# Row masks ahead of row scores, one norm instruction, low parts on VectorE, and contexts turned back as they get ready

## The chip, the cores and the metric

The kernel runs on one core of one Trainium2 chip. The metric is the device time of one execution in microseconds (us); the median of three runs is 2575.02. Engines are named as in the profile: PE is TensorE's matmul, PEld its weight load, DVE is VectorE, ACT is ScalarE, POOL is GpSimd, SP is SyncE.

## The reference

Six layers on x of shape (2, 1024, 256), float32, one after the other. The change touches the second (an attention of 16 heads with 16 elements each, rotary embedding and a causal mask) and the entry of the third (a feed-forward).

```python
x = x + 0.5 * _L0_ffn_ref(_layernorm(x), ...)
x = x + _L0_attn_ref(_layernorm(x), Wq, Wk, Wv, Wo)
x = x + 0.5 * _L0_ffn_ref(_layernorm(x), ...)
x = x + 0.5 * _L1_ffn_ref(x, W1, B1, W2, B2, LN_G, LN_B)   # six blocks
x = x + _L1_attn_ref(_layernorm(x), ...)
x = x + 0.5 * _L1_ffn_ref(x, ...)                            # six blocks

def _L0_attn_ref(h, Wq, Wk, Wv, Wo):          # B, S, H = 2, 1024, 256; nh = 16, hd = 16
    q, k, v = proj(Wq), proj(Wk), proj(Wv)    # h @ W.T, split into heads
    q, k = _apply_rope(q, cos, sin), _apply_rope(k, cos, sin)
    scores = einsum('bhqd,bhkd->bhqk', q, k) / sqrt(hd) + causal      # -inf above the diagonal
    ctx = einsum('bhqk,bhkd->bhqd', softmax(scores), v)
    return ctx.reshape(B, S, H) @ Wo.T
```

## The kernel before

Matmuls are made exact by splitting a float32 operand into a high part (rounded to fp32r) and a low part (the difference), and by adding three products: low by high, high by low, high by high.

The first attention (`pe_attend_a0`, `act_attend_a0`, `dve_attend_a0`) works in 8 groups of 4 heads; groups 0 to 3 are batch 0, groups 4 to 7 batch 1. The queries and keys of a group lie in one of four places (`QK`): `q_xb` and `k_xb` for groups 0 and 4, `xT` for 1, 3, 5 and 7, `q_own` and `k_own` for 2 and 6. Two heads are stacked in the partitions (`a`, 64 rows each), and there are two pairs (`p`). An order written out by hand, `PLAN`, made by `plan_a0` and walked by each engine (`run_a0`), sets the order of all words:

- U (`rows`, L1462, and `rows` on DVE, L1640): a block of scores by row, on PE, of which DVE takes the row maximum (L1651). Ten steps of four, `ROW_STEPS`. Four of the ten steps are diagonal with one block, two hold two blocks ("together"). In a diagonal one, two mask products (`causal`, L1416) are added, 64 columns each.
- J, N: the maxima of a group are joined, turned by PE, split in two parts, and taken by DMA into two more rows of the queries (SP and POOL issue them).
- T (`tiles`, L1494): scores by column, with masks in diagonal steps; ACT takes the exponential (L1585). Twelve steps a group, `TILE_STEPS`.
- A (`weighted`, L1512): the weighted sum of the values, with one row of ones for the sum of weights.
- X, C: ACT copies a half context out (L1595), PE turns it (`turn_context`, L1535), and DVE norms it (`normalise`, L1665): a reciprocal (L1671) and four products (L1676), one for each of four tiles.
- E (`turn_back`, L1543): PE turns the normed context of 512 tokens and 128 of its columns back; ACT takes its high part (L1610), DVE the low one (L1685). Four of them for a batch: k = 0 needs the first two groups of a batch, k = 1 the other two.
- O (`output`, L1551): the output product of 256 tokens; DVE adds it to x (L1692). Four for a batch.
- Y, R, H: the layer norm of the first tokens for the next feed-forward phase (`dve_early_norm`), its turning, and the high parts of that phase's first weights on ACT (`entry_high`, L668). Y 1 to 4 are small operations on 128x8 elements (L507 to L519), with three Newton steps; Y 5 and Y 6 apply the norm (L533).

U, N, C, E, O and R share a ring of three PSUM banks (`RING`, `ring`, L1408): PE may begin an item once DVE has freed the one three places before it. All engines take their words strictly in the order of `PLAN`. E and O are appended to it by `context` (L1343) with the delay that `late` gives in T steps; what is due after the last step comes at the end, in order.

The low parts of the next phase's first weights are made by POOL (`entry_low`, L677, called at L1845): four subtractions of 128x1024, once ACT has the high parts. The second attention's end does the same on POOL for the last phase.

Of the kernel before, what the change touches and what calls it, by code (L numbers as in the profile page):

```python
# [56 lines left out]
def build(nc, a):  # L57
# [4 lines left out]
    with ctx:  # L62
# [1223 lines left out]
        def plan_a0():  # L1286
# [36 lines left out]
            for j in range(beside, T_GROUP + AHEAD):  # L1323
# [3 lines left out]
                     4: [("Y", 4), ("H", 2)], 5: [("Y", 5), ("H", 3)], 6: [("R", 0, 0), ("R", 0, 1)],  # L1327
                     8: [("Y", 6)], 10: [("R", 1, 0), ("R", 1, 1)]}

# [13 lines left out]
            def context():  # L1343
                _, g, qc = lagging.pop(0)
                todo.append(("C", g, qc))
                i, b = (tile - 1) // 4 if tile < 2 * last_t else steps, g // GROUP
                for n in range(4 if qc and g % GROUP == GROUP - 1 else 0):
                    late.setdefault(i + 1 + n // 2, []).append(("E", b, n // 2, n % 2))
                    late.setdefault(i + 3 + n // 2, []).append(("O", b, n))

# [56 lines left out]
        def pe_attend_a0(pe):  # L1407
# [54 lines left out]
            def rows(g, u, p, a):  # L1462
# [11 lines left out]

                def masks(n):
                    for part in range(2 if diagonal else 0):
                        last = causal(a, dst[:, (n + 1) * width - PART:(n + 1) * width], 0, part,
                                      n == 0 and part == 0 if together else None)
                    return last

                if together:
                    for n in range(len(blocks)):
                        masks(n)
                for n, (qt, kc) in enumerate(blocks):
                    last = nc.tensor.matmul(dst[:, n * width:(n + 1) * width],  # L1485
                                            QK[g % 4][0][stack, p, qt * PART:(qt + 1) * PART],
                                            QK[g % 4][1][stack, p, kc * CHUNK:kc * CHUNK + width],
                                            start=not together, stop=together or not diagonal,
                                            skip_group_check=together)
                if diagonal and not together:  # L1490
                    last = masks(0)
                last.then_inc(ring_ready, 1)
# [50 lines left out]
            def turn_back(b, k, half):  # L1543
                dst = ring(("E", b, k, half))
                pe.wait_ge(ring_free, RING.index(("C", GROUP * b + GROUP - 1, 1)) + 1)
                for t in range(TPC):
# [4 lines left out]
            def output(b, r):  # L1551
                dst = ring(("O", b, r))
                pe.wait_ge(ring_free, RING.index(("E", b, 1, 1)) + 1)
                pe.wait_ge(a_low, 4)
# [84 lines left out]
        def dve_attend_a0(dve):  # L1639
# [25 lines left out]
            def normalise(g, qc):  # L1665
# [8 lines left out]
                at = g % GROUP * GROUP * HD0  # L1674
                for t in range(TPC):
                    last = nc.vector.tensor_tensor(  # L1676
                        ctx_n[:, TPC * qc + t, at:at + GROUP * HD0].rearrange("p (h d) -> p h d", h=GROUP),
                        src[:, t, :, 0:HD0], rec[:, t, :].unsqueeze(2).broadcast_to([PART, GROUP, HD0]), ALU.mult)
                last.then_inc(ring_free, 1)

# [31 lines left out]
            def piece(n, term):  # L1712
# [7 lines left out]
                if term and n < U_FROM:  # L1720
                    if n >= 2:
# [5 lines left out]
            dve.wait_ge(att_tab, 16)  # L1727
            run_a0(dict(Y=begin_next, R=low_early, S=lambda: dve_take(dve, p, at), P=piece, L=lambda k: norm[k](),
                        G=lambda: dve_low_input(dve, at[1], at[2]), U=rows, J=join_maxima, N=low_maxima, C=normalise, E=low_context, O=output))
# [79 lines left out]
        def _(pool):  # L1809
# [12 lines left out]
            for k in range(PHASES):  # L1822
# [17 lines left out]
                if k == 3:  # L1840
                    for c in range(EARLY):
                        pool.wait_ge(xn_early, EARLY + c + 1)
                        pool_residual(pool, c)
                if p.pre and k > 0:
                    entry_low(pool, nc.gpsimd, p, range(4))  # L1845
# [131 lines left out]
```

## Time and profile before

| | us |
|---|---|
| median of 3 runs (2574.69 to 2577.55) | 2575.02 |
| profiled execution | 2567.72 |
| its span | 2565.6 |
| PE busy in the span | 2497.0 (97%) |
| DVE busy | 1824.1 (71%) |
| ACT busy | 1390.6 (54%) |
| POOL busy | 412.9 (16%) |

The profile is of one execution, which lies 7.3 us under the median of the others. A busy PE is modelled: it counts a matmul's way through the array too, so a share near 100% can still hold waiting. Three views are used: busy time by stretch, a line's own view (count, shortest, median and longest duration, what its engine waited for), and the timeline in order of time.

### The profile page before, as it was taken

The page shows a single profiled execution, that of the slowest core. Times are in us where ns is not written, and L with a number is a line of the kernel's source. Part 1 is how long each engine was busy: PE and PEld are TensorE (multiplying, and loading weights), DVE is VectorE, ACT ScalarE, POOL GpSimd, SP SyncE. Part 2 cuts the span into 40 slices and gives each one's busy share as a digit, 9 for nine tenths or more (in the row PEclk, how much of TensorE's full clock was granted, in tenths as well). Part 3 has the DMA queues.
Part 4 walks back from the last instruction along what each step waited for, and adds up shares of the span by engine and source line. Part 5 has one row for each costly group of instructions (what it writes and reads, how often), then busy time and mean ns, then how long its engine had stood idle before and what let it go on. Part 6 is the DMA issues. An engine that isn't in the chain of part 4 may idle for free. (4 is left out here: it accounts for less than half of the span.)

```text
span 2565.6 us, 49366 instructions
## 1 busy us (share of the span) xinstructions
PE 2497.0 (97%) x16752; PEld 2097.8 (82%) x16752; DVE 1824.1 (71%) x3962; ACT 1390.6 (54%) x2455; POOL 412.9 (16%) x333
## 2 busy tenths in 40 slices
PE   7999998999999999999999999999999999999999
PEld 6865554888888888888888888888877888888888
DVE  6778886576767767777777777777776677677673
ACT  5425656555555555546555555565555555555553
POOL 0031001002212212310101001011001122122120
PEclk9999999999999999999999999999999999999999
DMA  4064440000000000000000000000000000000000
GB/s 167 17 148 68 61 75 2 34 34 0 34 33 1 33 33 0 21 21 1 22 2 21 21 1 21 1 21 21 0 33 5 30 34 33 1 33 33 0 6 27
DMA packets 19645, 73.79 MB, mean 29 GB/s; under 512 B 3857, under 2 KB 8721, under 8 KB 16145
## 3 DMA queue, kind: packets, MB, share of 16 engines
q1 hardware_dynamic: 18448, 71.65, 9.7%
q8 instruction: 73, 1.20, 0.2%
q14 instruction: 100, 0.81, 0.1%
q0 software_dynamic: 1024, 0.13, 0.0%
HBM read 61.02 MB, written 10.49 MB: 28 GB/s over the span
## 5 line engine op out<-in xcount | busy, mean ns | idle before, releaser
L391 PEld LDWEIGHTS ps<-w,hid 128*128 128x128 f32 x5376 | 699.2, 190 | 57.7 <-DVE rb L472 13.7
L391 PE MATMUL ps<-w,hid 128*128 128x256 f32 x5376 | 719.7, 283 | 2.0 <-DVE rb L472 1.5
L356 PE MATMUL ps<-xT,w 128*128 (+1 forms) x2688 | 703.6, 397 | 2.8 <-ACT xT L417 2.8
L556 DVE TENSOR_TENSOR hid<-gel,hid 128x512 fp32r<-128x512 f32 x448 | 402.4, 908 | 334.5 <-ACT hid L432 326.2
L426 ACT ACTIVATE gel<-ps,b 128x512 f32<-128x512 f32 x448 | 307.2, 686 | 549.9 <-issue 542.1
L356 PEld LDWEIGHTS ps<-xT,w 128*128 128x128 f32 x2688 | 478.2, 190 | 81.5 <-issue 3.2
L432 ACT ACTIVATE hid<-gel 128x512 fp32r<-128x512 f32 x448 | 272.6, 621 | 0.0
L941 PE MATMUL ps<-pT,v_sb 128*128 128x512 f32 (+3 forms) x1152 | 262.2, 358 | 2.8 <-DVE pT L1065 2.8
L915 PE MATMUL ps<-k_sb,q_sb 128*128 128x512 f32 (+3 forms) x1152 | 251.5, 351 | 0.6 <-DVE q_sb L1083 0.5
L1054 DVE TENSOR_REDUCE negmax<-ps 128x1 f32<-128x128 f32 (+7 forms) x256 | 192.3, 752 | 75.9 <-PE ps L918 74.7
L1015 ACT ACTIVATE pT<-ps 128x512 fp32r<-128x512 f32 (+3 forms) x384 | 179.0, 489 | 103.6 <-PE ps L928 103.3
L653 POOL TENSOR_TENSOR xb<-xn,rows 128x1024 f32 (+1 forms) x40 | 107.1, 2677 | 738.8 <-DVE xn L533 738.8
L1065 DVE TENSOR_TENSOR pT<-ps,pT 128x512 fp32r<-128x512 f32 (+3 forms) x384 | 205.8, 550 | 24.6 <-ACT pT L1015 22.6
L915 PEld LDWEIGHTS ps<-k_sb,q_sb 128*128 128x128 f32 x1152 | 192.7, 190 | 26.0 <-DVE q_sb L1083 1.2
L1651 DVE TENSOR_REDUCE nmx<-ps 128x1 f32<-128x512 f32 (+3 forms) x320 | 184.3, 631 | 38.6 <-PE ps L1485 24.7
L941 PEld LDWEIGHTS ps<-pT,v_sb 128*128 128x128 f32 x1152 | 183.9, 190 | 27.3 <-issue 7.3
L548 DVE TENSOR_TENSOR xT<-xTf,xT 128x1024 fp32r<-128x1024 f32 (+1 forms) x60 | 128.2, 2136 | 66.6 <-ACT xT L417 66.6
L1007 ACT ACTIVATE p_hi<-ps,negmax 128x640 f32<-128x640 f32 (+3 forms) x128 | 122.4, 957 | 89.5 <-DVE negmax L1054 87.0
L958 PE MATMUL ps<-xT,w_kvq 128*128 (+1 forms) x576 | 154.6, 408 | 12.0 <-ACT p_hi L1007 5.7
L958 PEld LDWEIGHTS ps<-xT,w_kvq 128*128 128x128 f32 x576 | 102.7, 189 | 37.1 <-issue 13.0
L1098 DVE SCALAR_TENSOR_TENSOR x<-ps,rowinv,x 128x256 f32 (+1 forms) x256 | 111.5, 477 | 26.2 <-PE ps L983 26.2
L983 PE MATMUL ps<-w_o,ctxT 128*128 128x256 f32 x768 | 123.1, 296 | 2.4 <-DVE ctxT L1073 1.4
(149 smaller groups left out, 2886.9 us busy)
## 6 DMA issues: line engine op xcount, KB each, us to landing
wraw<-in_wffn SPq DMA_DIRECT2D x12, 2048.0 KB, 7.4
wraw<-in_w_a SPq DMA_DIRECT2D x8, 1280.0 KB, 5.6
qk_dram<-rope_hl SPq DMA_DIRECT2D x16, 512.0 KB, 3.1
xT<-qk_dram SPq DMA_DIRECT2D x48, 128.0 KB, 5.5
x<-in_x SPq DMA_DIRECT2D x4, 512.0 KB, 7.9
xb<-in_wffn SPq DMA_DIRECT2D x2, 1024.0 KB, 6.9
rot<-in_rot SPq DMA_DIRECT2D x1, 2048.0 KB, 15.6
xb<-in_wffn SPq DMA_DIRECT2D x1, 2048.0 KB, 14.8
```

The source lines that it names most:

```text
L356: last = nc.tensor.matmul(ps[:, HPS + j % 4, :], w[par][:, wp, 0, k * HIDDEN + j * PART:k * HIDDEN + (j + 1) * PART], xT[:, xp, k, bass.ds ...
L391: last = nc.tensor.matmul(y_ps[:, t, :], hid[:, hp, j % 4, t * PART:(t + 1) * PART], w[par][:, wp, 1, j * DIM:(j + 1) * DIM], start=j == 0 ...
L426: nc.scalar.activation(gel[:, j % 4, :], ps[:, HPS + j % 4, :], ACT.Gelu, bias=b1[:, bass.ds((p.tab + blk) * HT + j, 1)]).then_inc(gelu_do ...
L432: nc.scalar.activation(hid[:, 0, j % 4, :], gel[:, j % 4, :], ACT.Copy).then_inc(round_done, 1)
L556: nc.vector.tensor_tensor(hid[:, 1, j % 4, :], gel[:, j % 4, :], hid[:, 0, j % 4, :].bitcast(f32), ALU.subtract).then_inc(low_done, 1)
L915: last = nc.tensor.matmul(dst, q_sb[:, h % 2, qp, q], k_sb[:, kp, k], start=x3 == 0, stop=x3 == 2 and not diagonal)
L941: last = nc.tensor.matmul(ps[:, AV_PS, cols], v_sb[:, vp, kt, :], pT[:, pp, m % PT_SLOTS, cols], start=kt == 0 and n == 0, stop=kt == 3 + ...
L958: last = nc.tensor.matmul(ps[:, projection_bank(which, half, i1, h), :], a1_piece(wp, which, h, k), xT[:, xp, k, bass.ds(b * SEQ + half * ...
L1015: nc.scalar.activation(pT[:, 0, m % PT_SLOTS, q0 * PART:], ps[:, T_BANKS[m % 2], q0 * PART:], ACT.Copy).then_inc(pt_high, 1)
L1054: nc.vector.tensor_reduce(negmax[:, h % 2, qt:qt + 1], score_view(qt), AX.X, ALU.max, negate=True).then_inc(max_ready, 1)
L1065: nc.vector.tensor_tensor(pT[:, 1, m % PT_SLOTS, q0 * PART:], ps[:, T_BANKS[m % 2], q0 * PART:], pT[:, 0, m % PT_SLOTS, q0 * PART:].bitcas ...
L1651: nc.vector.tensor_reduce(to, of, AX.X, ALU.max, negate=True).then_inc(ring_free, 1)
```

## The change

Five edits in the first attention:

- In `rows` on PE, the two masks of a diagonal block come ahead of the score in all diagonal steps; up to now only in the steps with two blocks.
- `normalise` makes one product over four tiles in place of four.
- `late` in `context`: a turn-back of k = 0 comes after the second group of a batch, for each half as its context is there, k = 1 after the fourth, and each output two or three steps after. Their waits in `turn_back` and `output` name the items that they need in place of the last of the batch. In the order that results, the turn-backs and outputs of batch 0 stand one to a step from step 1.7 to 4.5 (group.step) in place of two to a step from 4.2 to 4.5; of batch 1, turn-backs in 5.7, 6.3 and 7.6 and two outputs in 7.8 and 7.9 come out of the eight items at the end, and one turn-back and two outputs stay there.
- A new word, Z: the low parts of the next phase's first weights on DVE, one quarter in each of four steps of the last group. POOL no longer makes them for this phase (it still does for the last one).
- In `begin`, the second application of the early norm (Y 6) and its turning (R 1) come one step earlier.

```diff
@@ plan_a0
-                     8: [("Y", 6)], 10: [("R", 1, 0), ("R", 1, 1)]}
+                     7: [("Y", 6), ("Z", 0)], 8: [("Z", 1)], 9: [("R", 1, 0), ("R", 1, 1), ("Z", 2)],
+                     10: [("Z", 3)]}
...
-                for n in range(4 if qc and g % GROUP == GROUP - 1 else 0):
-                    late.setdefault(i + 1 + n // 2, []).append(("E", b, n // 2, n % 2))
-                    late.setdefault(i + 3 + n // 2, []).append(("O", b, n))
+                if g % GROUP == 1:
+                    late.setdefault(i + 2, []).append(("E", b, 0, qc))
+                if g % GROUP == GROUP - 1:
+                    late.setdefault(i + 1, []).append(("E", b, 1, qc))
+                    late.setdefault(i + 3, []).append(("O", b, 2 * qc))
+                    late.setdefault(i + 4, []).append(("O", b, 2 * qc + 1))
@@ rows on PE
-                def masks(n):
-                    for part in range(2 if diagonal else 0):
-                        last = causal(a, dst[:, (n + 1) * width - PART:(n + 1) * width], 0, part,
-                                      n == 0 and part == 0 if together else None)
-                    return last
-
-                if together:
-                    for n in range(len(blocks)):
-                        masks(n)
+                for n in range(len(blocks) if diagonal else 0):
+                    for part in range(2):
+                        causal(a, dst[:, (n + 1) * width - PART:(n + 1) * width], 0, part, n == 0 and part == 0)
                 for n, (qt, kc) in enumerate(blocks):
                     last = nc.tensor.matmul(dst[:, n * width:(n + 1) * width],
...
-                                            start=not together, stop=together or not diagonal,
-                                            skip_group_check=together)
-                if diagonal and not together:
-                    last = masks(0)
+                                            start=not diagonal, stop=n == len(blocks) - 1,
+                                            skip_group_check=diagonal)
                 last.then_inc(ring_ready, 1)
@@ turn_back, output
-                pe.wait_ge(ring_free, RING.index(("C", GROUP * b + GROUP - 1, 1)) + 1)
+                pe.wait_ge(ring_free, RING.index(("C", GROUP * b + 2 * k + 1, half)) + 1)
...
-                pe.wait_ge(ring_free, RING.index(("E", b, 1, 1)) + 1)
+                pe.wait_ge(ring_free, RING.index(("E", b, 1, r // 2)) + 1)
@@ normalise
-                for t in range(TPC):
-                    last = nc.vector.tensor_tensor(
-                        ctx_n[:, TPC * qc + t, at:at + GROUP * HD0].rearrange("p (h d) -> p h d", h=GROUP),
-                        src[:, t, :, 0:HD0], rec[:, t, :].unsqueeze(2).broadcast_to([PART, GROUP, HD0]), ALU.mult)
-                last.then_inc(ring_free, 1)
+                nc.vector.tensor_tensor(
+                    ctx_n[:, TPC * qc:TPC * qc + TPC, at:at + GROUP * HD0].rearrange("p t (h d) -> p t h d", h=GROUP),
+                    src[:, :, :, 0:HD0], rec[:].unsqueeze(3).broadcast_to([PART, TPC, GROUP, HD0]), ALU.mult)\
+                    .then_inc(ring_free, 1)
@@ run_a0 on DVE, POOL's walk
+            run_a0(dict(Z=lambda q: entry_low(dve, nc.vector, phase(1), (q,)), ...
...
-                if p.pre and k > 0:
+                if p.pre and k > 1:
                     entry_low(pool, nc.gpsimd, p, range(4))
```

## Rows read from the trace of the kernel before

**Rows 1.** Busy time by stretch: us, then PE, PEld, DVE, ACT, POOL.
```profile
380.00:400.00 20.00, 19.96 (x232) 10.36 (x235) 16.81 (x33) 13.90 (x21) 2.06 (x4) 1.00 0.02 3
```
**Rows 2.** Line L1504, groups 4, 5, 6: ns min/median/max, first to last start.
```profile
L1504 PEld LDWEIGHTS ps<-q_xb,k_xb x48: 182/186/188, 318.3 to 355.0; 50*128 50x128 f32 x48
...
L1504 PEld LDWEIGHTS ps<-xT x48: 182/186/188, 357.0 to 384.2; 50*128 50x128 f32 x48
...
L1504 PEld LDWEIGHTS ps<-q_own,k_own x48: 182/186/188, 386.2 to 413.1; 50*128 50x128 f32 x48
```
**Rows 3.** Line L1651, DVE idle before it until a mask: us, times.
```profile
  PE ps L1416: 13.0, 27
```
**Rows 4.** Line L680, the weights' low parts: ns min/median/max, first to last start.
```profile
L680 DVE TENSOR_TENSOR w<-xb,w x4: 1208/1212/1216, 10.3 to 16.6; 128x1024 fp32r<-128x1024 f32 x4
L680 POOL TENSOR_TENSOR w<-xb,w x4: 2341/2356/2373, 420.1 to 427.0; 128x1024 fp32r<-128x1024 f32 x4
```
**Rows 5.** Timeline of the last group: start us, us, engine, line, operation, idle before.
```profile
420.06 9.32 POOL L680 TENSOR_TENSOR w<-xb,w 128x1024 fp32r<-128x1024 f32 x4 [7.85 <-ACT w L674]
...
422.49 2.28 DVE L517 SCALAR_TENSOR_TENSOR nt<-nt,var 128x8 f32<-128x8 f32 x1
...
429.64 0.17 DVE L519 SCALAR_TENSOR_TENSOR rstd<-nt,rstd 128x8 f32<-128x8 f32 x1
...
431.97 1.94 PE L1570 MATMUL ps<-ident,xn 128*128 128x128 f32 x8 [4.45 <-DVE xn L533]
```
**Rows 6.** Busy time by stretch; behind POOL stands PE's granted clock.
```profile
414.50:427.50 13.00, 11.10 (x124) 5.16 (x120) 7.84 (x9) 12.64 (x19) 7.44 (x4) 1.00 0.00 1
...
430.47:440.71 10.24, 8.74 (x48) 3.97 (x52) 4.81 (x15) 4.67 (x7) 0.00 (x0) 0.50 0.00 0
440.71:450.17 9.46, 7.63 (x76) 3.06 (x76) 1.29 (x2) 6.93 (x10) 0.00 (x0) 1.00 0.01 2
450.17:456.83 6.66, 2.79 (x21) 2.13 (x20) 3.45 (x9) 2.77 (x5) 0.00 (x0) 1.00 0.83 315
457.77:461.19 3.42, 3.42 (x19) 3.42 (x18) 0.69 (x1) 0.00 (x0) 0.00 (x0) 0.50 0.00 0
```
**Rows 7.** Timeline of the tail, from the last context's norm to the last outputs.
```profile
451.94 0.61 DVE L1676 TENSOR_TENSOR ctx_n<-ps,rec 128x64 f32<-128x64 f32 x4
...
454.75 0.66 PE L1547 MATMUL ps<-ident,ctx_n 128*128 128x128 f32 x4 [0.54 <-DVE ctxT L1685]
455.44 0.60 ACT L1610 ACTIVATE ctxT<-ps 128x512 fp32r<-128x512 f32 x1 [0.49 <-PE ps L1547]
...
456.86 7.47 PE L1560 MATMUL ps<-w_o,ctxT 128*128 128x256 f32 x48 [1.46 <-DVE ctxT L1685]
```
**Rows 8.** Busy time of line L1547 alone, turn-backs of batch 0: us, PE, PEld.
```profile
325.48:343.82 18.34, 2.40 (x16) 1.70 (x16) 1.00 0.19 23
```
**Rows 9.** Timeline, the first two outputs of batch 0.
```profile
333.94 3.13 PE L1560 MATMUL ps<-w_o,ctxT 128*128 128x256 f32 x24
```
**Rows 10.** Lines L1676 and L1692 on DVE; who waited for L1676 (us, times).
```profile
L1676 DVE TENSOR_TENSOR ctx_n<-ps,rec x64: 211/215/227, 217.7 to 452.3; 128x64 f32<-128x64 f32 x64
...
  PEld ps L1485: 3.8, 6
...
L1692 DVE TENSOR_TENSOR x<-ps,x x8: 690/692/693, 335.7 to 464.4; 128x512 f32<-128x512 f32 x8
```
**Rows 11.** Timeline: row scores (L1485) ahead of masks (L1416), then masks ahead.
```profile
400.54 0.45 PE L1485 MATMUL ps<-xT 48*128 48x384 f32 x2
...
400.82 0.24 PE L1416 MATMUL ps<-steps_b 64*128 64x64 bf16 x4
...
406.28 0.31 PE L1416 MATMUL ps<-steps_b 64*128 64x64 bf16 x6
...
406.41 0.30 PE L1485 MATMUL ps<-xT 48*128 48x128 f32 x1
...
406.49 0.41 PE L1485 MATMUL ps<-xT 48*128 48x128 f32 x3
```

More of the change, by code:

```diff
@@ L1727, in dve_attend_a0 @@
             dve.wait_ge(att_tab, 16)
-            run_a0(dict(Y=begin_next, R=low_early, S=lambda: dve_take(dve, p, at), P=piece, L=lambda k: norm[k](),
+            run_a0(dict(Z=lambda q: entry_low(dve, nc.vector, phase(1), (q,)), Y=begin_next, R=low_early, S=lambda: dve_take(dve, p, at), P=piece, L=lambda k: norm[k](),
                         G=lambda: dve_low_input(dve, at[1], at[2]), U=rows, J=join_maxima, N=low_maxima, C=normalise, E=low_context, O=output))
```

## The prediction, made before the change was run

> **What bounds the kernel now.** I read the views in four steps. The busy time by stretch comes first: the change touches only the first attention, about 157 to 464 us of a 2565.6 us span, and the entry of the next feed-forward phase. In its steady part TensorE (PE) counts as busy 19.96 of 20 us and VectorE (DVE) 16.81 [rows 1]. Then the score line L1504, by tensor: group 4 starts at 318.3, group 5 at 357.0, group 6 at 386.2, so a usual group takes 29.2 us and group 4, which turns back and writes out batch 0, takes 38.7, 9.5 more [rows 2]. Then what the row maxima wait for: where a mask is the last product of a row score, DVE stood idle for it 13.0 us in all, 27 times [rows 3]. So PE and DVE hand a ring of three banks to and fro, and a little shorter hand-over is worth little. Last the timeline of the final group, where the large losses lie: a stall near 430 us, behind POOL's work on the weights, a half clock after it, and a chain of single steps from 451 to 464 us, in which one engine at a time works [rows 4 to 7].
>
> **Low parts from POOL to DVE.** Four subtractions of 128x1024 leave POOL, where one takes 2.356 us; the same shape took 1.212 us on DVE at the kernel's start [rows 4]. What they cost now stands in the timeline: POOL works from 420.06 for 9.32 us, and in that time a DVE operation on 128x8 elements, usually 0.17 us, takes 2.28 us and ends within 0.1 us of the end of a POOL subtraction. The Newton steps of the early norm are such operations; so the normalised rows come late, and PE waits 4.45 us until 431.97 to transpose them [rows 5]. Without POOL at work the steps take nine times about 0.2 us, and the rows are ready near 424, over 3 us before PE asks: this stall goes. On DVE the new work is 4 x 1.21 = 4.84 us, behind the early norm and in steps 7 to 10 of the last group, where DVE is busy 1.29 of 9.46 us [rows 6]. Queued behind a quarter on DVE are the low parts of two transposes and one output addition. None has PE at its heels: the next user of a bank comes three ring items later. So I cost the four at nothing; without that cover they cost at most 4.84 us. Behind them on POOL stands only residual work of the feed-forward phase. No DMA is moved; SP's load of the weights after next waits for the last weighted sum and comes earlier with it.
>
> After the stall the clock is granted at half (1.2 of 2.4 GHz) for 10.24 us, in which PE is busy 8.74 [rows 6]. At the full clock that work is half as long, 4.4 us; but in the 13 us before the stall ScalarE (ACT) was busy 12.64 [rows 6], so exponentials would soon set the pace. I take 6.5, between 4.4 and 8.74.
>
> **Contexts turned back early.** For batch 1, one turn-back and two of four outputs move from the tail into steps 6 to 9 of the last group, and two turn-backs move into groups 5 and 6. The four turn-backs of batch 0 held PE's weight loads, which pace them, for 1.70 us: 0.43 each [rows 8]. Two outputs in a row took 3.13 us to their last end at full clock, so some 3.0 until PE is free and 1.5 for one [rows 9]. In the last group that adds 0.43 + 3.0 = 3.4 us to PE. At the full clock PE was idle 9.46 - 7.63 = 1.83 us there [rows 6], of which I count 1.4 as filled: +2.0.
>
> So 427.53 to 450.17, today 22.64 us, becomes 6.5 + 9.46 + 2.0 = 18.0: **-4.6**. Ends: 4.4 + 9.46 + 3.4 - 1.83 = 15.4 (-7.2) and 8.74 + 9.46 + 3.4 = 21.6 (-1.0).
>
> The tail then. Today DVE's norm ends at 451.94 + 0.61 = 452.55; four turn-backs follow, of which the last takes PE 0.66 us and starts on ACT at 455.44 for 0.60 us; after DVE's low part, 0.82 us later with the hand-overs, the four outputs start at 456.86 and end at 464.33, partly at half clock, and the feed-forward phase takes over at about 464.1 [rows 7]. Left in the tail afterwards: the norm, 0.2 us shorter (below), one turn-back, ACT, DVE, two outputs. From 452.35 that is 0.15 + 0.66 + 0.05 + 0.60 + 0.82 + 3.0 = 5.3 us, to 457.6: -6.5. What comes late next is this chain itself.
>
> The clock decides the rest. Rows: it was halved for 3.42 us from 457.77, after 6.66 us in which PE was busy 2.79 [rows 6]. The new tail has PE busy about 1.3 of 4.3 us; a drop like that is likelier than not, and 3.42 us at half speed loses 1.7. Today's outputs bear such a drop (7.47 us, where four at 1.5 make 6.0), so if it stays, the tail gains **-4.8**, without it -6.5. I take the drop.
>
> The Trainium skill, "TensorE: Matmul & The Clock Gate", section "Part 1: The HAM clock gate", says that the throttled state is the default and activity releases it. It speaks against the change at this place: a shorter tail is an emptier one. By that rule the drop stays and moves into the feed-forward phase, and the sum is the one with the drop; a shorter idle stretch that ends before any drop would give the other. The trace has both drops behind idle stretches, as the rule has it.
>
> For batch 0 the same eight items lose their pairing: today group 4 pays 9.5 us for 4 x 0.43 + 4 x 1.5 = 7.7 us of PE [rows 2, 8, 9]. Singly placed, an item should cost its PE time and little else; most of the 1.8 over it goes. I take **-1.5** (ends 0 and -3.5). For the two turn-backs moved into groups 5 and 6, **+0.9** (0 to 1.3).
>
> **One norm instruction.** Sixteen times, four instructions of 0.215 us, which overlap into 0.61 us [rows 7, 10], become one of 256 elements. No row has it; between 64 elements (0.215) and 512 (0.692), both from PSUM, a line gives 0.42 us, so 0.2 saved. Ends for one: 0.21 and 0.69 us. PE waited for this norm 6 times [rows 10]; of 13 norms in the steady groups I count half, 13 x 0.2 / 2: **-1.3** (ends -5.2 and +1). Two more lie in the last group, where DVE has time, and one in the tail, counted there.
>
> **Masks first.** Nothing is removed: in the four diagonal single-block steps two masks change places with the score, 128 times. Now, with masks last, the two scores of a pair run 400.54 to 400.99 and their masks end at 401.06: 0.07 us behind. Where the kernel already puts masks first, the first score starts 0.13 us behind the first mask with four masks to a score pair, so some 0.065 for two [rows 11]. These cancel. The wait for a free bank now stands on a mask in place of a score; behind it on PE stand the same scores and products as before. Exposed are at most the 27 times that DVE waited for a mask [rows 3]: ends -27 x 0.07 = -1.9 and +27 x 0.13 = +3.5. I take **-0.5**.
>
> **Sum**, against the profiled execution (2567.72 us, span 2565.6): -4.6 - 4.8 - 1.5 + 0.9 - 1.3 - 0.5 = -11.8. The shown runs' median is 2575.02, 7.3 above the profiled one; the change touches nothing that differs between them, so I take 2575.02 - 11.8 = 2563.2. Own range 2558 to 2567.
>
> **The rivals.**
> First, the last group is bound by another engine. For it: ACT was busy 12.64 of 13 us before the stall, and DVE gets 4.84 us more. Against it: ACT was busy only 6.93 of 9.46 us later on, DVE 1.29 [rows 6]. If PE waits out the four quarters, the sum is -7.0: 2568.0.
> Second, more is hidden: no drop of the clock (1.7), the last group at its better end (2.7), the moved items in PE's waits (1): about -17.2, 2557.8. For it: PE waits for DVE in every group; against it: PE's own time sets the steps without row scores.
> Third, slower: masks ahead of the score break the side-by-side running of a pair's two halves, since the second half's masks and score stand behind the first half's score on PE. The pair of 400.54 takes 0.52 us; one after the other it would take some 0.35 more, on 64 pairs 22 us: 2585.4. It decides from 0.2 us a pair on. Against it: where masks stand first already, the next three scores start together at 406.49, 0.08 us behind the first [rows 11].
> Fourth, the change does not do what it says: PE's wait near 430 stays, as the rows to be transposed hang on something else. Then the last group only takes on the moved items (+2.0), and with the tail and the small terms (-4.8 - 2.4) 2569.8 is left. Against it: the small DVE operations are back at 0.17 us once POOL is done [rows 5].
>
> **How the numbers follow.** Forecast 0.70, first rival 0.13, second 0.09, third 0.04, fourth 0.04. The time is the forecast's, 2563.2. A range of 2557 to 2569 takes in the forecast with the bounds of its unknown terms and most of the first two rivals, and leaves out under 2 in 10. About 0.2%, 5.15 us, is what a measurement of this kernel can tell from no change; the borders are 2569.9 and 2580.2. Faster: 0.92; within: 0.05; slower: 0.03.
>
> **What would show it.** In the profile after: no subtraction of weights on POOL near 420 us; Newton steps of 0.17 us; the transposes of the early norm start at once behind those of the context, near 427.5; no half clock there. Between the last weighted sum and the first feed-forward product some 7 us in place of 14. A norm instruction near 0.42 us. Group 0 stays at 29 us or a little less, group 4 near 32, group 3 longer by what it took over, groups 1 and 2 by half a microsecond. I am wrong if a steady group grows by over 1 us (masks), if DVE's quarters end behind the last exponentials, or if the clock falls in the last group all the same.

## The result, and the profile after

The change takes the median from 2576.67 to 2568.31 us (nine executions of each, on the same chips): a ratio of 0.9963, 95% interval 0.9952 to 0.9973. That is 8.4 us less, where 11.8 were forecast. The profiled execution took 2563.31 us with a span of 2561.1; that of before 2567.72 with 2565.6.

First the attention by stretches, in the kernel before: group 0, groups 1 to 4, groups 5 and 6, the last group, and the tail from the last weighted sum to the first product of the feed-forward phase. Columns as in [rows 1]: stretch, us, busy time of PE, PEld, DVE, ACT and POOL, PE's granted clock (1.00 is 2.4 GHz, 0.50 is 1.2), then the DMA share and GB/s.

```profile
202.13:231.40 29.27, 28.84 (x319) 15.76 (x317) 23.31 (x47) 18.80 (x26) 4.20 (x6) 0.94 0.51 83
231.40:357.66 126.26, 125.10 (x1382) 69.74 (x1380) 103.97 (x217) 79.76 (x112) 8.23 (x16) 1.00 0.40 53
357.66:415.16 57.50, 55.93 (x649) 29.92 (x647) 46.62 (x113) 38.54 (x54) 4.11 (x8) 1.00 0.29 60
415.16:450.17 35.01, 26.83 (x234) 11.74 (x233) 16.70 (x31) 24.45 (x34) 9.32 (x4) 0.85 0.00 1
450.17:464.17 14.00, 10.10 (x69) 9.47 (x69) 5.53 (x12) 2.77 (x5) 0.00 (x0) 0.88 0.39 150
```

The same stretches of the changed kernel:

```profile
203.03:233.31 30.28, 30.05 (x320) 16.30 (x318) 23.13 (x44) 18.82 (x26) 3.13 (x5) 0.87 0.45 68
233.31:359.63 126.32, 124.99 (x1382) 66.52 (x1380) 103.16 (x193) 79.64 (x112) 8.24 (x16) 1.00 0.40 53
359.63:418.63 59.00, 57.10 (x656) 29.09 (x654) 47.54 (x103) 39.52 (x56) 4.11 (x8) 1.00 0.28 59
418.63:449.63 31.00, 27.86 (x262) 14.23 (x261) 14.54 (x32) 24.61 (x35) 0.00 (x0) 0.94 0.00 1
449.63:459.31 9.68, 6.51 (x33) 6.12 (x33) 2.07 (x4) 1.19 (x2) 0.00 (x0) 0.67 0.56 217
```

The last group gains 35.01 - 31.00 = 4.0 us and the tail 14.00 - 9.68 = 4.3. Groups 1 to 6 ahead of them, where the forecast had -2.4 (items of batch 0, turn-backs, norm, masks), gain nothing: groups 1 to 4 are 0.06 longer, groups 5 and 6 1.5 longer. These four stretches give 0.06 + 1.50 - 4.01 - 4.32 = -6.8. Group 0 is 1.0 longer and starts 0.9 later in this pair of executions, and the rest of the program is 0.4 longer: -4.5, the difference of the two spans. What group 0 has to do with the change is a question of its own, below.

The last group after the change, as a timeline (start, us, engine and line; in brackets the idle time before and what ended it), answers to [rows 4, 5]. Line numbers shift by a few from kernel to kernel: here L1500 makes the scores by column, L1543 the turn-backs, L1556 the outputs, L1566 the turning of the early norm:

```profile
423.63 0.16 DVE L516 TENSOR_TENSOR nt<-rstd 128x8 f32<-128x8 f32 x1
...
425.23 0.17 DVE L519 SCALAR_TENSOR_TENSOR rstd<-nt,rstd 128x8 f32<-128x8 f32 x1
425.43 1.38 DVE L533 TENSOR_SCALAR xn<-x,mv,rstd 128x256 f32<-128x256 f32 x4
...
431.20 1.12 PE L1535 MATMUL ps<-ident,ctx_raw 128*128 128x128 f32 x4
432.11 1.25 PE L1566 MATMUL ps<-ident,xn 128*128 128x128 f32 x8
...
438.30 2.35 DVE L680 TENSOR_TENSOR w<-xb,w 128x1024 fp32r<-128x1024 f32 x2
...
442.60 1.68 PE L1556 MATMUL ps<-w_o,ctxT 128*128 128x256 f32 x12
...
444.75 1.94 ACT L1581 ACTIVATE pT_first<-ps 128x1024 f32<-128x1024 f32 x2 [2.39 <-PE ps L1500]
444.92 1.22 DVE L680 TENSOR_TENSOR w<-xb,w 128x1024 fp32r<-128x1024 f32 x1
```

All nine Newton steps now take 0.16 to 0.17 us and end at 425.40; the normalised rows follow, and PE turns them at 432.11 directly behind the contexts, with no wait. The 4.45 us of [rows 5] are gone. The quarters on DVE take 1.2 us each and end at 446.14, 3.5 us before the last weighted sum does. And two outputs stand on PE between scores: at 444.75 ACT had waited 2.39 us for PE's scores, which came behind the output of 442.60.

The tail, answering to [rows 7], and the granted clock around it and around 429 us, answering to [rows 6]:

```profile
451.40 0.42 DVE L1671 TENSOR_TENSOR ctx_n<-ps,rec 128x256 f32<-128x256 f32 x1
...
454.06 5.46 PE L1556 MATMUL ps<-w_o,ctxT 128*128 128x256 f32 x24 [1.46 <-DVE ctxT L1680]
```

```profile
425.70:429.12 3.42, 2.00 (x24) 1.12 (x24) 1.11 (x4) 3.42 (x6) 0.00 (x0) 1.00 0.00 0
429.12:432.53 3.41, 3.39 (x20) 1.60 (x19) 0.17 (x1) 2.42 (x4) 0.00 (x0) 0.50 0.00 0
449.63:453.01 3.38, 1.26 (x9) 0.84 (x8) 0.68 (x2) 0.97 (x2) 0.00 (x0) 1.00 0.68 223
453.01:459.84 6.83, 5.78 (x26) 5.72 (x27) 1.67 (x3) 0.22 (x1) 0.00 (x0) 0.50 0.46 197
```

One turn-back and two outputs are left, as planned. But the clock falls to 1.2 GHz at 453.01 for 6.83 us, twice the drop of before, and both outputs lie in it: 5.46 us, where the same pair took 3.13 at the full clock [rows 9]. In the last group the clock falls too, for 3.41 us instead of 10.24, behind 3.42 us in which ACT was busy throughout and PE for 2.00.

### The profile page after: what moved, and what is told of

Its sections match the earlier page's. It is cut to its first block and busy times, and to the rows that moved or that the text cites. A ratio compares the mean times of both kernels' runs of the same rounds, so it can differ in the third digit from the quotient of the medians.

```text
span 2561.1 us, 49318 instructions
## 1 busy us (share of the span) xinstructions
PE 2497.3 (98%) x16752; PEld 2093.2 (82%) x16752; DVE 1820.5 (71%) x3918; ACT 1390.0 (54%) x2455; POOL 403.9 (16%) x329
## 5 line engine op out<-in xcount | busy, mean ns | idle before, releaser
L1647 DVE TENSOR_REDUCE nmx<-ps 128x1 f32<-128x512 f32 (+3 forms) x320 | 184.7, 632 | 36.8 <-PE ps L1483 35.6
```

The lines of the kernel that those rows point to most:

```text
L1647: nc.vector.tensor_reduce(to, of, AX.X, ALU.max, negate=True).then_inc(ring_free, 1)
```

## The experiments

### One part at a time

All against the kernel before. The low parts alone (word Z, the earlier Y and R, POOL without this phase):

```diff
-                     8: [("Y", 6)], 10: [("R", 1, 0), ("R", 1, 1)]}
+                     7: [("Y", 6), ("Z", 0)], 8: [("Z", 1)], 9: [("R", 1, 0), ("R", 1, 1), ("Z", 2)],
+                     10: [("Z", 3)]}
...
-                if p.pre and k > 0:
+                if p.pre and k > 1:
```

> The low parts on VectorE alone, all else as before. Theory (POOL's subtractions held up VectorE's small operations, and PE's wait and the half clock behind it came of that): the Newton steps take 0.17 us each, the transposes of the early norm start directly behind those of the context, and the time from the start of group 7's scores to the first feed-forward product falls from 49.0 us by 4.5 to 7 us; the whole by as much. Rival 1 (ACT's exponentials and weight copies bound the last group): the wait at the transposes goes, but PE waits for ACT in its place, and under 3 us are won. Rival 2 (the four quarters on VectorE come too late for the feed-forward phase or for the low parts of the turned rows): a new wait of PE on VectorE, some 2 to 5 us, takes the gain away.

Measured: 2569.99 us, ratio 0.9975 (0.9965 to 0.9985). Contexts turned back early, alone (the new `late` and its two waits):

```diff
-                for n in range(4 if qc and g % GROUP == GROUP - 1 else 0):
...
+                if g % GROUP == 1:
+                    late.setdefault(i + 2, []).append(("E", b, 0, qc))
+                if g % GROUP == GROUP - 1:
+                    late.setdefault(i + 1, []).append(("E", b, 1, qc))
...
```

> The new places of turn-backs and outputs alone. Theory (the tail loses half its chain, but an item set into a group with row scores costs its PE time and a little more, since PE and VectorE both go without the next bank): the tail from the last weighted sum to the first feed-forward product falls from 14 us to about 9; group 4 falls by 5 to 6 us, group 3 rises by 4, groups 1, 2, 5 and 6 by 0.8 to 1.1 each; in all -1 to -4 us. Rival (single items hide in the waits between PE and VectorE): groups 1, 2, 5 and 6 rise by at most 0.4 each, groups 3 and 4 together fall by 2 or more, in all -6 to -9 us.

Measured: 2576.87 us, 1.0002 (0.9993 to 1.0012). Masks ahead of the row scores, alone:

```diff
+                for n in range(len(blocks) if diagonal else 0):
+                    for part in range(2):
+                        causal(a, dst[:, (n + 1) * width - PART:(n + 1) * width], 0, part, n == 0 and part == 0)
...
-                if diagonal and not together:
-                    last = masks(0)
```

> Masks ahead of scores alone. Theory (the two orders cost PE the same, only the hand-over to VectorE is a little shorter): a steady group is 0 to 0.3 us shorter, the whole 0 to 2.5 us. Rival (masks first break the side-by-side running of the two halves): a steady group is over 1 us longer, the whole 8 us or more.

Measured: 2570.54 us, 0.9987 (0.9974 to 1.0000). The norm in one instruction, alone:

```diff
-                for t in range(TPC):
-                    last = nc.vector.tensor_tensor(
...
+                nc.vector.tensor_tensor(
+                    ctx_n[:, TPC * qc:TPC * qc + TPC, at:at + GROUP * HD0].rearrange("p t (h d) -> p t h d", h=GROUP),
```

> One norm product in place of four alone. Theory (0.61 us become 0.42; half of it shows in the steady groups): a steady group is 0.1 to 0.3 us shorter, the whole 1 to 2.5 us. Rival (VectorE's time at that place is hidden by PE's next products): a steady group is the same within 0.05 us, and the whole changes by under 0.5 us, which the trace tells and the times do not.

Measured: 2576.10 us, 1.0002 (0.9990 to 1.0014).

By stretches, as above: of the low parts alone the last group (the tail has 13.99 us, as before); of the contexts alone groups 1 to 4, 5 and 6, the last group and the tail.

```profile
423.25:451.21 27.96, 24.41 (x235) 11.63 (x233) 13.03 (x35) 24.33 (x34) 0.00 (x0) 0.94 0.00 1
```

```profile
240.88:367.95 127.07, 125.75 (x1382) 69.61 (x1380) 103.99 (x217) 79.62 (x112) 8.20 (x16) 1.00 0.39 53
367.95:427.41 59.46, 57.55 (x656) 30.79 (x654) 47.90 (x115) 39.52 (x56) 4.10 (x8) 1.00 0.28 58
427.41:462.86 35.45, 29.19 (x263) 14.29 (x261) 18.77 (x34) 24.92 (x35) 9.33 (x4) 0.90 0.00 1
462.86:472.76 9.90, 6.54 (x32) 5.99 (x33) 2.26 (x7) 1.19 (x2) 0.00 (x0) 0.66 0.56 212
```

Then groups 1 to 4 and 5 and 6 with the norm alone, and with the masks alone:

```profile
238.27:364.46 126.19, 125.09 (x1383) 69.16 (x1381) 103.06 (x193) 79.73 (x112) 8.20 (x16) 1.00 0.39 53
364.46:421.96 57.50, 55.91 (x648) 29.58 (x646) 46.20 (x101) 38.54 (x54) 4.10 (x8) 1.00 0.29 61
```

```profile
240.71:366.38 125.67, 124.53 (x1382) 67.00 (x1380) 103.83 (x217) 79.73 (x112) 8.19 (x16) 1.00 0.39 53
366.38:423.52 57.14, 55.56 (x650) 28.39 (x648) 46.55 (x113) 38.54 (x54) 4.10 (x8) 1.00 0.29 61
```

What follows. The low parts take 35.01 - 27.96 = 7.05 us from the last group and nothing from the tail: the stall hung on POOL's work, and the fourth rival falls. Part of the 7.05 is the execution's clock: other profiles that leave the last group as it was have it at 33.24 us (norm alone), 36.21 (masks alone) and 32.85 (a run further down), so against single executions the part is worth some 5 to 8 us; the medians give 5.6 (2575.61 to 2569.99). The contexts alone gain 4.1 in the tail and pay for it: +0.8 in groups 1 to 4, +2.0 in groups 5 and 6, +0.4 in the last group, where the stall still is and the mean clock happens to be higher, 0.90 against 0.85; their rival, items that hide in waits, falls. The norm takes 0.91 + 0.42 = 1.3 us of busy time from DVE in the steady groups and 0.07 us from their length, as its rival had it. The masks take 0.59 + 0.36 = 0.95; the third rival falls. Added up, groups 1 to 6 come to +0.81 + 1.96 - 0.07 - 0.59 - 0.36 = +1.75, and the whole change has +1.56: the parts hardly act on each other there.

The medians don't follow these rows so well. The masks alone gain 5.1 us by the median and 1 us by the groups, and their executions lie between 2566.5 and 2584.5. What differs from one execution to the next is shown further down.

### The contexts taken out of the whole

The whole change with the old `late` and its waits, and the whole change with the old `late` for batch 0 alone (the edit of the second is shown):

```diff
-                if g % GROUP == 1:
+                for n in range(4 if not b and qc and g % GROUP == GROUP - 1 else 0):
+                    late.setdefault(i + 1 + n // 2, []).append(("E", b, n // 2, n % 2))
+                    late.setdefault(i + 3 + n // 2, []).append(("O", b, n))
+                if b and g % GROUP == 1:
...
```

> The changed kernel with turn-backs and outputs back in their old places (masks first, one norm product, low parts on VectorE stay). Theory (once the stall is gone, the moved items are no gain: the tail gives 4.3 us, the last group, now bound by PE and ACT in turn, takes 3.0 for them, and the groups 2.8): it is 1 to 2 us faster than the changed kernel, about 0.9957 of the kernel before; the groups 1, 2, 3, 5 take 29.0 us each, group 4 38.6, group 7 up to the last weighted sum about 28, the tail 14. Rival (the moved items are a good half of the gain, as predicted): it is 3 to 5 us slower than the changed kernel, about 0.998.

> The changed kernel with batch 0's turn-backs and outputs in pairs in group 4 as before, batch 1's in their new places. Theory (an item by itself costs as much as one of a pair and VectorE's order on top): groups 1 to 4 together fall from 126.3 to 125.6 us or less, 0.7 to 1.0 less than in the changed kernel. Rival (single items are cheaper, as predicted): they rise by 1 to 2 us.

Measured: 2564.55 us, 0.9960 (0.9945 to 0.9976), without the contexts; 2563.89 us, 0.9963 (0.9944 to 0.9982), with batch 0 in pairs. Neither can be told from the whole change (0.9963): this part earns nothing that these runs resolve. The trace of the second settles what batch 0 costs singly: in pairs, groups 1 to 4 take 125.38 us, where the whole change takes 126.32, so the single items cost 0.9 us more than pairs, as was expected there.

```profile
243.64:369.02 125.38, 124.50 (x1382) 66.89 (x1380) 103.06 (x193) 79.73 (x112) 8.20 (x16) 1.00 0.38 52
```

Why a turn-back in a step with row scores costs more than its 0.43 us of weight loads is seen at step 2.3, in the timeline without the contexts (from the row scores of the next step on), and then with them (the whole change). L1480 and L1483 make the row scores, L1644 and L1647 take their maxima; L1543 is the turn-back, L1606 and L1680 its high and its low part:

```profile
270.37 0.40 PE L1480 MATMUL ps<-xT 48*128 48x512 f32 x2
270.80 3.41 DVE L1644 TENSOR_REDUCE nmx<-ps 128x1 f32<-128x512 f32 x6 [0.61 <-PE ps L1480]
271.06 0.99 PE L1480 MATMUL ps<-xT 48*128 48x512 f32 x2
```

```profile
272.52 0.66 PE L1543 MATMUL ps<-ident,ctx_n 128*128 128x128 f32 x4
...
273.67 0.40 PE L1483 MATMUL ps<-xT 48*128 48x512 f32 x2
273.84 0.69 DVE L1680 TENSOR_TENSOR ctxT<-ps,ctxT 128x512 fp32r<-128x512 f32 x1 [0.93 <-ACT ctxT L1606]
274.45 3.40 DVE L1647 TENSOR_REDUCE nmx<-ps 128x1 f32<-128x512 f32 x6
274.59 1.09 PE L1483 MATMUL ps<-xT 48*128 48x512 f32 x2 [0.16 <-DVE ctxT L1680]
```

Without a turn-back the maxima start 270.80 - 270.37 = 0.43 us behind the start of their row scores; with one 274.45 - 273.67 = 0.78, because DVE takes its work in order and stands 0.93 us idle for ACT's high part before it can make the low part that is queued ahead of the maxima. PE's next row scores wait for that low part. So a turn-back costs some 0.6 us on PE (0.66 to its last end) and 0.35 behind it, about 0.95. The step as a whole bears this out: from the weighted sum ahead of it (267.48 without, 270.20 with) to one behind it (273.16 and 276.80) it grew from 5.68 to 6.60 us, by 0.92. Twice that is near the 1.96 of groups 5 and 6.

### The clock in group 0

In the profiled execution of before, group 0 took 29.27 us with a mean clock of 0.94. In the four single parts above it took 36.0 to 38.5, though three of the four leave PE's work in it as it was. Here are two stretches of the low-parts kernel, the one before the clock falls and the one at half clock, and then its timeline ahead of the fall, of which one of eight pairs of products is shown:

```profile
194.00:199.50 5.50, 5.50 (x15) 2.36 (x13) 4.32 (x7) 1.91 (x2) 4.33 (x6) 1.00 0.27 92
199.50:226.80 27.30, 27.24 (x194) 15.24 (x193) 15.49 (x30) 11.16 (x15) 3.90 (x3) 0.50 0.49 78
```

```profile
194.93 0.50 PE L1474 MATMUL ps<-w_qkv 128*128 128x512 f32 x1
195.36 0.49 PE L1486 MATMUL ps<-xT 48*128 48x512 f32 x1
```

Here PE makes row scores of group 1 ahead of time; a product over 128 rows, which the kernel before has there already, and a row score over 48 take turns. PE counts as busy all the time; the clock falls to 1.2 GHz near 199.5 and comes back 27.30 us later, of which PE is busy 27.24. The profiled execution of before had a drop of only 3.4 us in group 0. To test whether this decides between executions, each of those 128-row products is made twice (the first result is overwritten by the second, so the output stays the same and only work is added, 8 products of 128x512; below, this edit is called the line of group 0). On the changed kernel, and on the kernel before:

```diff
                 if g == 1 and u in (2, 3):
-                    nc.tensor.matmul(dst, w_qkv[:, 1, V_W:V_W + PART], w_qkv[:, 1, V_W:V_W + CHUNK], start=True, stop=True)
+                    for _ in range(2):
+                        nc.tensor.matmul(dst, w_qkv[:, 1, V_W:V_W + PART], w_qkv[:, 1, V_W:V_W + CHUNK], start=True, stop=True)
```

> The changed kernel with a second product of 128 rows by 512 columns beside each of the eight that stand ahead of row scores just before group 0 (some 1.7 us of PE). Theory (what differs between executions, and most of what group 0 takes over 29.2 us, is the clock that falls near 200 us and stays low for 3 to 31 us): the clock does not fall there or rises again at once, group 0 takes 29 to 31 us, the granted clock of all executions is at 0.994 or more, and the time is 3 to 7 us under the changed kernel's. Rival (the clock falls there all the same): 1 to 2 us slower than the changed kernel, with the same spread.

> The kernel before with the second product of 128 rows beside each of the eight ahead of group 0, and nothing else. Theory (the kernel before pays for the low clock in group 0 in nearly every execution, and its profile of 2567.7 us was one of the few that did not): group 0 takes under 30 us, the executions agree within 3 us, and the median falls by 5 to 9 us, to 2567 to 2571; against it the changed kernel with the same products (2559.8) is then 7 to 11 us faster, which is the change without the chance in group 0. Rival (the kernel before has its loss elsewhere): 1 to 2 us slower.

Measured: 2559.84 us for the changed kernel with it (0.9937; 0.9924 to 0.9950), executions between 2558.73 and 2560.93; 2568.02 us for the kernel before with it (0.9966; 0.9953 to 0.9978). Of the changed kernel with it, the doubled product and the stretch from 199.5 us, to be read beside the rows above:

```profile
194.61 0.73 PE L1478 MATMUL ps<-w_qkv 128*128 128x512 f32 x2
```

```profile
199.50:226.80 27.30, 26.85 (x300) 14.62 (x299) 21.70 (x42) 16.03 (x24) 5.18 (x6) 1.00 0.50 79
```

So 8 x (0.73 - 0.50) = 1.8 us of additional PE work make the kernel before 7.0 us faster (2575.01 without it on the same chip), and the spread of the changed kernel's executions narrows: without the line it reaches from 2553.61 us at a mean clock of 0.999 to 2571.86 at 0.989. In the five profiles with the line group 0 runs at the full clock and takes 27.7 to 27.9 us; in one of them (the repetition below) the clock still fell for 6.83 us, from 190.85 us on, ahead of the doubled products, and group 0 started 3.8 us later.

With the line on both sides the change is worth 0.9966 - 0.9937 = 0.29% or, with the repetition below (0.9943), 0.23%: 7.5 or 5.9 us, against 6.8 from the first pair of traces. The traces of the two kernels with the line give less: groups 1 to 7 and the tail take 228.92 us in the kernel before and 226.18 in the changed one, 2.7 less. The profiled execution of that kernel before was its fastest (2563.13 us; the others reach 2569.30, where agreement within 3 us had been expected), with a last group of 32.85 us:

```profile
414.41:447.26 32.85, 25.79 (x234) 10.94 (x233) 16.70 (x31) 24.43 (x34) 9.32 (x4) 0.90 0.00 1
```

So the clock in the last group and the tail, too, differs from one execution to the next, and a pair of profiles gives 2.7 or 6.8 us for the same change by the executions that it holds.

### The contexts at the full clock of group 0, and placed elsewhere

With that line in both, the whole change again, and the whole change without the contexts, on the same chip:

> The changed kernel with the second product ahead of group 0 once more, on the chip of the next one, for a comparison without the chance in group 0: 2558 to 2562.

> The same with turn-backs and outputs back in their old places (masks, norm, low parts on VectorE and the second product stay). Theory (the traces' sum: tail +4.3, last group -3.0, groups -2.8): 0 to 2.5 us faster than warm_again. Rival (the early turn-backs pay as predicted, some 5 us): 3 us or more slower.

Measured: 2561.47 us, 0.9943 (0.9931 to 0.9956), with the contexts turned back early; 2558.67 us, 0.9935 (0.9920 to 0.9949), without. The last group and the tail, first with, then without:

```profile
419.38:450.37 30.99, 27.89 (x263) 14.28 (x261) 14.54 (x32) 24.61 (x35) 0.00 (x0) 0.94 0.00 1
450.37:460.04 9.67, 6.50 (x32) 6.12 (x33) 2.06 (x4) 1.19 (x2) 0.00 (x0) 0.67 0.58 219
```

```profile
413.94:442.96 29.02, 25.68 (x234) 11.89 (x233) 12.65 (x29) 24.32 (x34) 0.00 (x0) 0.88 0.00 1
442.96:455.28 12.32, 8.61 (x69) 7.99 (x69) 5.33 (x9) 2.77 (x5) 0.00 (x0) 1.00 0.45 170
```

In this pair early contexts take no more than 2.65 us from the tail, since the short tail runs at a mean clock of 0.67 and the long one at 1.00. They add 1.97 in the last group, and in the same two traces 126.23 - 125.41 = 0.82 in groups 1 to 4 and 59.01 - 57.06 = 1.95 in groups 5 and 6: 2.1 us lost in all. The two intervals overlap, so the 2.8 us between the medians carry the sign that the traces give rather than prove it.

Neither tail always has the clock of this pair. The long one, in seven profiles, has a drop in four (13.8 to 14.3 us) and none in three (12.3 to 12.5); the short one, in five, has a drop of 6.83 us in three (9.7 to 9.9) and of 3.41 in two (8.7). The changed kernel with the line of group 0, the first time, is one of the two:

```profile
447.82:456.50 8.68, 5.51 (x33) 5.12 (x34) 2.06 (x4) 1.19 (x2) 0.00 (x0) 0.80 0.65 244
```

With the drop in the long tail (13.82 us, the run without the contexts further up) groups 1 to 7 and the tail take 225.6 us against the 226.0 of the whole change: still no gain from the contexts.

Last, a placement that follows the waits: batch 0 in pairs as before; the two turn-backs of batch 1's first half behind the last row scores (steps 6.8 and 6.9), where no maxima stand behind them; in the last group one turn-back and no output; the first two outputs in the tail, where PE otherwise waits for the last context:

```diff
+                if g == GROUPS - 1 and qc:
+                    todo.append(("O", 1, 0))
...
+                elif g % GROUP == 1:
+                    late.setdefault((GROUPS - 2) * len(TILE_STEPS) + 8 + qc, []).append(("E", b, 0, qc))
+                elif g == GROUPS - 1:
...
+                    if qc:
+                        todo.append(("O", b, 1))
```

> The changed kernel with batch 0's items in pairs in group 4 as before; of batch 1, the two turn-backs of k = 0 behind the last row scores of group 6, and the two early outputs not in the last group but in the tail, where PE waits: one while ACT copies the last context, one while VectorE norms it. Theory (an item costs its PE time wherever PE or VectorE has work, and nothing in a wait of PE): the groups fall by 2 us against the changed kernel, the last group by 2.5 to 3, the tail rises by 1 to 1.5, in all 3 to 4 us faster. Rival (PE's order makes the last context and its turn-back wait behind the outputs, so that the tail rises by 3 us): 0 to 2 us faster.

> Both: the outputs of batch 1 in the tail's waits, batch 0 in pairs, and the second product ahead of group 0. Theory (the two gains lie in different stretches and add): 5 to 7 us under the changed kernel with the second product alone (2559.8), 2553 to 2555, with executions that agree within 3 us. Rival (the clock drops that the one avoids come back in the other's stretch): 2556 to 2559.

Measured: 2559.25 us, 0.9936 (0.9923 to 0.9948); with the line of group 0 in addition 2556.05 us, 0.9920 (0.9907 to 0.9933), less than both kernels. The first is more than was expected (3 to 4 us under the changed kernel; its ratio lies 0.27% lower, some 7 us): the tail, which was to rise by 1 to 1.5 us, fell by 1.3. The second lies 3.8 us under the 2559.84 of the changed kernel with the line, where 5 to 7 were expected, and 5.4 under its repetition; groups 1 to 7 and the tail give 5.7 (220.45 us against 226.18). Of the second, groups 5 and 6, last group and tail, and its tail as a timeline:

```profile
356.93:414.67 57.74, 56.50 (x656) 29.00 (x654) 47.02 (x100) 39.40 (x56) 4.11 (x8) 1.00 0.29 60
414.67:443.63 28.96, 26.23 (x240) 12.51 (x238) 13.89 (x35) 24.71 (x35) 0.00 (x0) 0.88 0.00 1
443.63:451.97 8.34, 6.88 (x56) 6.67 (x57) 3.35 (x6) 1.20 (x2) 0.00 (x0) 1.00 0.68 251
```

```profile
445.45 1.68 PE L1565 MATMUL ps<-w_o,ctxT 128*128 128x256 f32 x12
...
449.03 3.10 PE L1565 MATMUL ps<-w_o,ctxT 128*128 128x256 f32 x24 [1.46 <-DVE ctxT L1689]
```

With the same two turn-backs groups 5 and 6 now take 57.74 us against 59.00, the last group is as short as without any item (28.96 against 29.02), and the tail, with PE at work in its first half, keeps the full clock, as in the trace without the line (8.34 us there as well): the last two outputs take 3.10 us in place of 5.46.

## Why the prediction was right or wrong

The direction held and the time lies in the range, but the gain was taken too large: -11.8 us forecast, -8.4 measured. Of the 5.1 us between 2563.2 and 2568.31, 1.7 are the kernel before itself, with 2576.67 for 2575.02. That the time lies in the range is in part luck: most of the small terms came out otherwise than forecast, and single executions of the changed kernel spread over 18 us by a clock that the prediction did not weigh. By its steps:

- **Low parts, last group: -4.6 forecast, -4.0 traced.** The mechanism held: the Newton steps went from up to 2.28 us to 0.17, PE's wait is gone, nobody waits for a quarter on DVE. The Trainium skill, "SBUF — State Buffer", section "SBUF: two separate sides", says that VectorE and GpSimd share a pair of ports: of a VectorE operation with two inputs from SBUF and a GpSimd one that reads SBUF, whoever starts first holds it for the whole instruction; [rows 5] and the timeline after agree with it, 2.28 us beside POOL's subtraction and 0.17 without. Alone, the part gains 7.05 in its trace, where the forecast's own terms without the contexts give 6.7. So the moved contexts cost the last group 31.00 - 27.96 = 3.0 us at the same mean clock, not 2.0: outputs stand in front of scores that ACT waits for. The clock fell there after all, for 3.41 us, which was named as a sign of being wrong; it was a third of the old drop.
- **Tail: -4.8 forecast, -4.3 traced.** The chain came out as worked (norm, one turn-back, ACT, DVE, two outputs). That the drop stays was right, its size was not in this execution: 6.83 us instead of 3.42, so both outputs were slow, 5.46 us against 3.13, where 1.7 had been counted as lost. By the other tails above, the gain lies between 2.65 and 5.3 us from one execution to the next, and the tail itself at 8.7 to 9.9 us, not at the "some 7" named. The Trainium skill, "TensorE: Matmul & The Clock Gate", section "Part 1: The HAM clock gate", calls the throttled state the default, which activity releases; this tail agrees with it, at a mean clock of 0.66 to 0.80 in five profiles against 1.00 in the two where two outputs fill its idle half.
- **Items of batch 0 placed singly: -1.5 forecast, +0.8 traced. The step failed, also in its sign and outside its bounds (0 to -3.5).** It took the 1.8 us over pure PE time for a loss of the pairing. Group 4 did become short, 33.2 us in place of 38.7 [rows 2], near the 32 named (group 4 of the changed kernel, 326.39 to 359.63); but the items cost more where they went: beside a usual 29.2 us for each of the four groups, the eight cost 127.07 - 116.8 = 10.3 us singly and 126.26 - 116.8 = 9.5 in pairs, where 8.0 were forecast. Groups 1 and 2 grew by 0.8 and 0.7 us, where half a microsecond was named. A turn-back in a step with row scores costs its PE time and, by DVE's order, about 0.35 us of the maxima behind it.
- **Two turn-backs in groups 5 and 6: +0.9 forecast, +1.96 traced**, over the upper bound of 1.3, for the same reason. The bounds counted PE and left out what DVE has queued.
- **Norm: -1.3 forecast, -0.07 traced.** The instruction came out at 0.42 us as interpolated. The failing step is the half of 13 that was to count: DVE's 1.3 us became idle time, since PE then waited for DVE's next work instead: in groups 1 to 6 its weight loads had waited 3.1 us for the norm (5 times) and 23.6 for the row maxima; with the norm alone it is none and 26.8. The part on "a little shorter hand-over" said so and the sum did not follow it.
- **Masks: -0.5 forecast, -0.95 traced**, inside the bounds, no pair broken up.
- **"The change touches nothing that differs" between the profiled execution and the median.** This assumption failed. What differs is how long the clock stays low in group 0, ahead of all that was argued about; the profiled execution of before was one with a short drop. On the traces the four stretches give -6.8, the medians -8.4. The 1.6 between them lie within what group 0 and the other short drops do from one execution to the next: last group and tail of before add up to 49.0 us in its profile, but to 32.85 + 12.50 = 45.4 in that of the kernel before with the line of group 0, which changes nothing in them. Which of these the 1.6 belong to is not settled, nor what decides the clock in a given execution.

Of the rivals, the first gave 2568.0, nearest to what was measured, but not by its cause: PE did not wait out the quarters. (The third comes to 2585.6 by its own terms, 64 x 0.35 = 22.4, not 2585.4; nothing hangs on it.) What was missing was DVE's order in the steady groups, 4.0 us of the 5.0 between -11.8 and -6.8; the rest lies in the last group and the tail.

## What to carry to other kernels

Before work is moved into a steady loop, look at what each engine has queued behind it in order, not only at the busy time of the engine that does it: here 0.6 us of PE became 0.9. Work that can move belongs where the engine waits anyway, and filling such a place can pay twice, as the tail at the full clock shows (8.34 us against 9.68). And a profile is one execution: where the medians stand 7 us above it, find the stretch whose clock differs before trusting a sum of small terms.

## What the runs showed of the hardware

The clock can fall, and stay low, in a stretch that PE counts as fully busy: from 199.5 us on for 27.30 us, with PE busy for 27.24 of them, behind 5.50 us busy to the last. Its length is not fixed: in the nine profiles without the eight further products a drop that starts between 197.7 and 205.2 us lasts from 3.4 to 37.5 us, and group 0 took from 29.3 to 41.5 us; with them, 27.7 in four profiles and 27.9 in that of the kernel before, though one of the five has a drop of 6.83 us just ahead of them. Whether the rows of the products, their order or their number does it was not tried. By the rule of the Trainium skill cited above activity releases the throttle; the stretch of 27.30 us shows no release for that long, so this trace and the plain rule do not agree there.
